# A clamp of 16 norms moved from GpSimd to VectorE in the local attention of a transformer kernel

## The chip, the cores and the metric

The kernel is one program on one core of a Trainium2 chip. The metric is its device time in microseconds, the median of several runs. The profile comes from one execution and shows five engines: TensorE (PE, with PEld for its weight loads), VectorE (DVE), ScalarE (ACT), GpSimd (POOL) and SyncE (SP), which issues the DMAs. Each engine runs its own list of instructions in order, and semaphores tie the lists together.

## The reference

It takes `x` (16 batches of 256 tokens, 128 wide) through four residual blocks, each on a layer norm of `x`: cross attention to a context of 64 tokens, a feed-forward block that itself holds two layers of local attention with an MLP, a second cross attention, and a mixture of eight experts. The change lies in the local attention, which both layers run. Cut to it:

```python
def l2norm(t):
    return t / jnp.clip(jnp.linalg.norm(t, axis=-1, keepdims=True), 1e-12)
...
qkv = h @ wqkv                      # 8 heads of 64
q, k, v = jnp.split(qkv, 3, axis=-1)
q = l2norm(q) * qs
k = l2norm(k) * ksc
q, k = rotary_xpos(q, k)
o = local_attention(q, k, v)        # windows of 64, own and previous
x = x + o.transpose(0, 2, 1, 3).reshape(b, n, INNER) @ wo
```

## The kernel before, in words

The 4096 tokens are T = 32 tiles of 128. The stages (setup, cross attention, local attention, MLP, local attention, MLP, cross attention, experts) stand in one long list of steps; a stage enters the list some T steps after the one before it. Each step calls, for every live stage, one function per engine (`tensor`, `scalar`, `vector`, `gpsimd`, `sync`), and each function writes the instructions of several tiles at different depths of the pipeline: `n = s - 2` means that step s works on tile s - 2. The order within a function is written out by hand, and it is the order in which the engine runs.

In class `Local` a tile (k counts tiles over both layers) goes through these lines, in VectorE's order within a step:

- line 1154 adds the output projection (TensorE, line 962) of tile s - 7 to the residual `y`. Just before it line 1150 takes the reciprocals of the softmax sums of tile s - 5.
- line 1161 sums the squares of q and k of tile s - 2 into 16 sums per token, `stat[:, 32:48]`. The squares come from ScalarE (lines 1075 and 1109).
- line 1167 takes the row maxima of the scores of tile s - 4 from PSUM, and line 1171 multiplies them by the inverse norms, 8 elements per partition, both inputs in `stat` in SBUF.
- line 1178 copies q of tile s - 3 out of PSUM, lines 1123 and 1125 make the two rotary products of k (tile s - 2) and, after lines 1191 and 1197, of q (tile s - 1).

GpSimd's order in a step: line 1221 adds the two rotary products of q (tile s - 2), line 1226 clamps the 16 sums of tile s - 2 to between 1e-24 and 2^48, line 1232 multiplies the exponentials of tile s - 5 by their reciprocals (128x1024), line 1238 adds the rotary products of k, and line 1245 scales them by the inverse norms. ScalarE takes the logarithm of the clamped sums (line 1069), then the squares of q (line 1075), then exp(-0.5 x) of the logarithm (line 1080), two copies (lines 1086, 1093), and the eight exponentials of the softmax with their sums (line 1102), which wait for line 1171; then the squares of k (line 1109). TensorE's mask product (line 976) waits for these exponentials, its transposes of them (line 1040) for line 1232, and its second projection (line 919) for the rotation of k.

`after(eng, sem, count)` waits if the count is positive. `s_ss` counts line 1161, `s_cl` the clamp, `s_mx` lines 1167, 1171 and 1150. Without a wait, an instruction may begin before the one ahead of it on its engine has ended.

Of the kernel before, what the change touches and what calls it, by code (L numbers as in the profile page):

```python
# [12 lines left out]
ALU = mybir.AluOpType  # L13
# [6 lines left out]
T = B * S // P  # L20
# [9 lines left out]
NORM_CAP = 2.0 ** 48  # L30
# [5 lines left out]
UNROLL = 4  # L36
# [63 lines left out]
def after(eng, sem, count):  # L100

    if count > 0:
        eng.wait_ge(sem, count)
# [753 lines left out]
class Local(Phase):  # L857


    def __init__(self, g):  # L860
        super().__init__(g, "a")
        self.mem = g.ctx
        self.s_tab, self.s_z, self.s_h, self.s_hc, self.s_vc, self.s_t, self.s_kc, self.s_s, self.s_en, self.s_et, self.s_o, \
            self.s_oc, self.s_y, self.s_yc, self.s_qk, self.s_v, self.s_sq, self.s_r, self.s_ss, self.s_n, self.s_hr, \
            self.s_wh, self.s_wr, self.s_nq, self.s_qc, self.s_mx, self.s_e, self.s_ec, self.s_rt, self.s_cl = (g.sem(f"a_{i}") for i in (
                "tab", "z", "h", "hc", "vc", "t", "kc", "s", "en", "et", "o", "oc", "y", "yc", "qk", "v", "sq", "r", "ss", "n",
                "hr", "wh", "wr", "nq", "qc", "mx", "e", "ec", "rt", "cl"))
        self.s_d, self.s_vx = [g.sem(f"a_d{i}") for i in range(UNROLL)], [g.sem(f"a_vx{i}") for i in range(4)]
        nt = UPS * 2 * LD
        self.rtab = self.sb("rtab", 2 * nt)  # L870
        self.h = self.many("h", UNROLL, D)
        self.hT, self.hTr = self.many("hT", UNROLL, D, F32R), self.many("hTr", UNROLL, D, F32R)
        self.wqh, self.wqr = self.sb("wqh", 3 * INNER, F32R), self.sb("wqr", 3 * INNER, F32R)
        self.sq = self.sb("sq", 2 * INNER)
        self.rot, self.rot2 = self.many("rot", 2, 2 * INNER), self.sb("rot2", 2 * INNER)
        self.stat = self.many("stat", UNROLL, 64)
        self.banks = []
        for l, (qk, t, a, b, s) in enumerate(((0, 2, 4, 5, 6), (6, 2, 0, 1, 4))):
            self.banks.append([self.bank(f"ps_qk{l}", qk, 2), self.bank(f"ps_t{l}", t, 2), self.bank(f"ps_a{l}", a),
                               self.bank(f"ps_b{l}", b), self.bank(f"ps_s{l}", s, 2)])  # L880
# [168 lines left out]
    def scalar(self, act, l, s):  # L1049
        g = self.g  # L1050
        ps_qk, ps_t, ps_a, ps_b, ps_s = self.banks[l]
        if s == -3:
            if not l:
                settle(act, self.setup.totals())
            act.wait_ge(g.s_aw, g.n_aw * (l + 1))
            act.activation(self.wqh[:, :], g.wqkv[:, :], ACT.Copy).then_inc(self.s_wh, 1)
        n = s - 4
        if 0 <= n < T:
            k = T * l + n
            act.wait_ge(self.s_v, k + 1)  # L1060
            after(act, self.s_o, k - 2)
            act.activation(self.vt[n % UNROLL][:, :], ps_b[:, :], ACT.Copy).then_inc(self.s_vc, 1)
        n = s - 2
        if 0 <= n < T:
            k, t = T * l + n, self.stat[n % UNROLL]
            if l and n == 0:
                act.preload_act_table_set("natural_log_exp_and_others")
            act.wait_ge(self.s_cl, k + 1)
            act.activation(t[:, 32:48], t[:, 32:48], ACT.Ln, scale=2.0 ** ROOT_SHIFT).then_inc(self.s_rt, 1)
        n = s - 1  # L1070
        if 0 <= n < T:
            k = T * l + n
            act.wait_ge(self.s_qk, 2 * k + 1)
            after(act, self.s_ss, k)
            act.activation(self.sq[:, 0:INNER], ps_qk[:, 0:INNER], ACT.Square).then_inc(self.s_sq, 1)
        n = s - 2
        if 0 <= n < T:
            k, t = T * l + n, self.stat[n % UNROLL]
            act.wait_ge(self.s_rt, 2 * k + 1)
            act.activation(t[:, 48:64], t[:, 32:48], ACT.Exp, scale=-0.5).then_inc(self.s_rt, 1)  # L1080
        n = s - 3
        if 0 <= n < T:
            k, u, b = T * l + n, n % 2, n // 2
            act.wait_ge(self.s_t, k + 1)
            after(act, self.s_s, k - 2)
            act.activation(self.kTr[b % 2][:, :].rearrange("p (r t) -> p r t", t=S)[:, :, P * u:P * u + P],
                           ps_t[:, 512:1024].rearrange("p (r t) -> p r t", t=P), ACT.Copy).then_inc(self.s_kc, 1)
        n = s
        if 0 <= n < T:
            k = T * l + n  # L1090
            act.wait_ge(self.s_h, k + 1)
            after(act, self.s_v, k - UNROLL + 1)
            act.activation(self.hT[n % UNROLL][:, :], ps_a[:, 0:P], ACT.Copy).then_inc(self.s_hc, 1)
        n = s - 4
        if 0 <= n < T:
            k, stat = T * l + n, self.stat[n % UNROLL]
            act.wait_ge(self.s_mx, 3 * k + 2)
            after(act, self.s_et, k - 1)
            for i in range(2 * LP):
                e, pair = divmod(i, LP)  # L1100
                root = 48 + 2 * pair + e
                act.activation(self.e[n % 2][:, P * i:P * i + P], ps_s[:, P * i:P * i + P], ACT.Exp, bias=stat[:, 24 + i:25 + i],  # L1102
                               scale=stat[:, root:root + 1], accum_out=stat[:, 8 + i:9 + i]).then_inc(self.s_e, 1)
        n = s - 1
        if 0 <= n < T:
            k = T * l + n
            act.wait_ge(self.s_qk, 2 * k + 2)
            after(act, self.s_ss, k)
            act.activation(self.sq[:, INNER:], ps_qk[:, INNER:], ACT.Square).then_inc(self.s_sq, 1)  # L1109
        n = s - 5  # L1110
        if 0 <= n < T:
            k = T * l + n
            act.wait_ge(self.s_et, k + 1)
            after(act, self.s_o, k - 1)
            act.activation(self.eT[n % 2][:, :], ps_t[:, :], ACT.Copy).then_inc(self.s_ec, 1)  # L1115
# [13 lines left out]
    def vector(self, v, l, s):  # L1129
        g = self.g  # L1130
# [15 lines left out]
        n = s - 5  # L1146
        if 0 <= n < T:
            k, stat = T * l + n, self.stat[n % UNROLL]
            v.wait_ge(self.s_e, 8 * k + 8)
            v.reciprocal(stat[:, 16:24], stat[:, 8:16]).then_inc(self.s_mx, 1)  # L1150
        n = s - 7
# [3 lines left out]
        n = s - 2  # L1155
        if 0 <= n < T:
            k = T * l + n
            v.wait_ge(self.s_sq, 2 * k + 2)
            after(v, self.s_rt, 2 * (k - 4) + 2)
            norms = self.stat[n % UNROLL][:, 32:48]  # L1160
            v.reduce_sum(norms, self.sq[:, :].rearrange("p (h d) -> p h d", d=LD), axis=AX_X).then_inc(self.s_ss, 1)  # L1161
        n = s - 4
        if 0 <= n < T:
            k, stat = T * l + n, self.stat[n % UNROLL]
# [8 lines left out]
        n = s - 3  # L1173
# [18 lines left out]
        n = s  # L1192
# [18 lines left out]
    def gpsimd(self, p, l, s):  # L1211
        g = self.g
        if s == -3 and not l:
            settle(p, self.setup.totals())
            self.clear(p)
            self.mlp.clear(p)
        n = s - 2
        if 0 <= n < T:
            k, r = T * l + n, self.rot[n % 2][:, 0:INNER]
            p.wait_ge(self.s_r, 4 * k + 2)  # L1220
            p.tensor_tensor(r, r, self.rot2[:, 0:INNER], ALU.add).then_inc(self.s_nq, 1)  # L1221
        n = s - 2
        if 0 <= n < T:
            k, norms = T * l + n, self.stat[n % UNROLL][:, 32:48]
            p.wait_ge(self.s_ss, k + 1)
            p.tensor_scalar(norms, norms, 1e-24, NORM_CAP, ALU.max, ALU.min).then_inc(self.s_cl, 1)
        n = s - 5
        if 0 <= n < T:
            k = T * l + n
            p.wait_ge(self.s_mx, 3 * k + 3)  # L1230
            e3 = self.e[n % 2][:, :].rearrange("p (r k) -> p r k", k=P)
            p.tensor_tensor(e3, e3, self.stat[n % UNROLL][:, 16:24].unsqueeze(2).broadcast_to([P, 8, P]), ALU.mult)\  # L1232
                .then_inc(self.s_en, 1)
        n = s - 2
        if 0 <= n < T:
            k, r = T * l + n, self.rot[n % 2][:, INNER:]
            p.wait_ge(self.s_r, 4 * k + 4)
            p.tensor_tensor(r, r, self.rot2[:, INNER:], ALU.add).then_inc(self.s_n, 1)  # L1238
        n = s - 2
        if 0 <= n < T:  # L1240
            k, t = T * l + n, self.stat[n % UNROLL]
            p.wait_ge(self.s_n, 2 * k + 1)
            p.wait_ge(self.s_rt, 2 * k + 2)
            r = self.rot[n % 2][:, INNER:].rearrange("p (h d) -> p h d", d=LD)
            p.tensor_tensor(r, r, t[:, 56:64].unsqueeze(2).broadcast_to([P, LH, LD]), ALU.mult).then_inc(self.s_n, 1)  # L1245
# [476 lines left out]
```

## Time and profile before

| what | value |
|---|---|
| median of 3 runs | 1215.89 us (1212.9 to 1216.38) |
| the profiled execution | 1216.38 us, of which span 1214.6 us |
| PE busy | 1102.7 us (91%) |
| DVE busy | 1030.6 us (85%) |
| ACT busy | 917.9 us (76%) |
| POOL busy | 749.8 us (62%) |
| mean granted TensorE clock | 0.975 |

Span is the time from the first instruction to the last. A busy share is an average over all stages, and matmuls are pipelined, so PE's share says how long it had something in flight, not that it ran at its peak. The local attention stages lie at about 175 to 440 us and 530 to 805 us.

### The profile page before, as it was taken

Reading aid. Unit: us, or ns where it says so; the run is one execution under the profiler, and the core shown is the slowest. Engines: PE = TensorE matmul, PEld = TensorE weight load, DVE = VectorE, ACT = ScalarE, POOL = GpSimd, SP = SyncE. Lnnn points to the kernel's source line nnn. Section 1 sums busy time; section 2 is a strip of 40 time slices with the busy share of each in tenths; the row PEclk is TensorE's granted clock in tenths of the full one; section 3 lists DMA queues with packets and bytes.
Section 4 is the critical chain, followed back from the end, with each engine's and each line's share of the span. In section 5 each row is a group of like instructions: output and inputs, shape, how many; then the busy total and the mean of one; then the engine's idle time right before and its main releaser. Section 6 shows DMA issues by size and latency. Waiting matters only on the chain.

```text
span 1214.6 us, 33606 instructions
## 1 busy us (share of the span) xinstructions
PE 1102.7 (91%) x11412; PEld 924.2 (76%) x11412; DVE 1030.6 (85%) x2339; ACT 917.9 (76%) x2552; POOL 749.8 (62%) x1152
## 2 busy tenths in 40 slices
PE   6899967999999989978999999989989998999996
PEld 4777745777777779966777777778867776799996
DVE  4899967999999967878999999958879998499988
ACT  4889857888888875548888888875568897777772
POOL 4799936766766754446766766744479995344431
PEclk9999988999999999989999999999989999799999
DMA  6000000111111112101112211111100000000000
GB/s 195 20 2 1 4 15 21 27 22 28 27 22 28 23 24 59 36 20 28 27 22 45 79 22 26 23 25 29 26 1 2 2 2 2 3 15 12 14 15 18
DMA packets 62409, 30.80 MB, mean 25 GB/s; under 512 B 46197, under 2 KB 56481, under 8 KB 62242
## 3 DMA queue, kind: packets, MB, share of 16 engines
q1 hardware_dynamic: 59474, 27.15, 9.4%
q8 instruction: 95, 1.56, 0.6%
q10 hardware_dynamic: 2768, 1.51, 0.4%
q14 instruction: 72, 0.59, 0.2%
HBM read 9.77 MB, written 2.10 MB: 10 GB/s over the span
## 4 chain that ended last, share of the span: by engine, by line
PE 50%; DVE 20%; issue 14%; ACT 9%; POOL 5%; DMA 1%; DVEq 0%; SPq 0%; ACTq 0%; POOLq 0%
PE m_ps_y L1511 6%; PE a_ps_a L962 4%; PE a_ps_qk L919 4%; PE a_ps_s L935 4%; PE a_ps_t L1004 4%; DVE a_rot L1125 3%; DVE x_e L691 3%; PE f_ps_y L1298 3%; DVE a_qT L1178 2%; PE f_ps_g L1309 2%; PE a_ps_qk L920 2%; PE a_ps_qk L921 2%; PE f_ps_a L1316 2%; PE m_ps_h L1498 2%; PE m_ps_h L1500 2%
## 5 line engine op out<-in xcount | busy, mean ns | idle before, releaser
L1102 ACT ACTIVATE a_e<-a_ps_s,a_stat 128x128 f32<-128x128 f32 x512 | 226.5, 464 | 8.5 <-DVE a_stat L1171 6.0
L1238 POOL TENSOR_TENSOR a_rot<-a_rot 128x512 f32<-128x512 f32 x64 | 82.6, 1291 | 122.9 <-DVE a_rot L1125 121.1
L1232 POOL TENSOR_TENSOR a_e<-a_e,a_stat 128x1024 f32<-128x1024 f32 x64 | 121.4, 1896 | 10.4 <-DVE a_stat L1150 5.8
L1102 ACT ACTIVATION_READ_ACCUMULATOR a_e<-a_ps_s,a_stat 128x1 f32 x512 | 108.3, 211 | 0.0
L1345 ACT ACTIVATE f_gl<-f_ps_g,vec 128x128 f32<-128x128 f32 (+1 forms) x192 | 55.8, 361 | 58.3 <-PE f_ps_g L1309 58.2
L1221 POOL TENSOR_TENSOR a_rot<-a_rot 128x512 f32<-128x512 f32 x64 | 81.7, 1277 | 17.9 <-DVE a_rot L1125 17.9
L1040 PE MATMUL a_ps_t<-c,a_e 128*128 128x128 f32 x512 | 69.0, 278 | 24.2 <-issue 18.2
L740 DVE TENSOR_REDUCE x_stat<-x_ps_s 128x16 f32<-128x1024 f32 x64 | 77.1, 1205 | 12.5 <-PE x_ps_s L546 12.4
L1123 DVE TENSOR_TENSOR a_rot<-a_ps_qk,a_rtab 128x512 f32<-128x512 f32 x128 | 86.3, 674 | 0.0
L1125 DVE TENSOR_TENSOR a_rot<-a_ps_qk,a_rtab 128x512 f32<-128x512 f32 x128 | 86.3, 674 | 0.0
L919 PE MATMUL a_ps_qk<-a_wqh,a_hT 128*128 128x512 f32 x128 | 64.4, 503 | 21.9 <-DVE a_rot L1125 21.4
L1167 DVE TENSOR_REDUCE a_stat<-a_ps_s 128x8 f32<-128x1024 f32 x64 | 77.8, 1215 | 6.9 <-PE a_ps_s L935 6.9
L1161 DVE TENSOR_REDUCE a_stat<-a_sq 128x16 f32<-128x1024 f32 x64 | 77.4, 1210 | 3.6 <-ACT a_sq L1109 3.4
L1040 PEld LDWEIGHTS a_ps_t<-c,a_e 128*128 128x128 f32 x512 | 55.6, 142 | 31.4 <-issue 23.2
L691 DVE TENSOR_TENSOR x_e<-x_ps_s,x_stat 128x512 f32<-128x512 f32 (+1 forms) x96 | 79.3, 851 | 0.1
L1029 PE MATMUL a_ps_b<-a_eT,a_vt 128*64 128x64 f32 x1536 | 69.3, 226 | 5.6 <-ACT a_eT L1115 5.6
L1115 ACT ACTIVATE a_eT<-a_ps_t 128x1024 f32<-128x1024 f32 x64 | 67.7, 1058 | 5.9 <-PE a_ps_t L1040 5.9
L589 PE MATMUL x_ps_t<-c,x_e 128*128 128x128 f32 x512 | 70.8, 282 | 1.3 <-ACT x_e L652 1.3
L267 POOL TENSOR_SCALAR f_st<-f_st 128x1 f32<-128x1 f32 x64 | 16.0, 251 | 89.2 <-DVE f_st L262 89.1
L962 PEld LDWEIGHTS a_ps_a<-lwo,a_oT 128*128 128x128 f32 x512 | 66.6, 191 | 5.2
L1171 DVE TENSOR_TENSOR a_stat<-a_stat 128x8 f32<-128x8 f32 x64 | 68.6, 1072 | 2.2
L1245 POOL TENSOR_TENSOR a_rot<-a_rot,a_stat 128x512 f32<-128x512 f32 x64 | 66.7, 1043 | 5.0
(204 smaller groups left out, 3694.5 us busy)
## 6 DMA issues: line engine op xcount, KB each, us to landing
a_vx<-a_vt SPq DMA_DIRECT2D x64, 128.0 KB, 2.3
a_h<-y SPq DMA_DIRECT2D x64, 32.0 KB
f_h<-y SPq DMA_DIRECT2D x64, 32.0 KB
out_dram<-x SPq DMA_DIRECT2D x32, 64.0 KB, 1.5
a_h<-y SPq DMA_DIRECT2D x64, 31.8 KB
f_h<-y SPq DMA_DIRECT2D x64, 31.8 KB
w<-in_L_ffn_w_dram SPq DMA_DIRECT2D x2, 768.0 KB, 5.6
x<-in_x_dram SPq DMA_DIRECT2D x1, 768.0 KB, 5.4
```

Source lines behind the costliest of these rows:

```text
L691: v.tensor_tensor(self.e[n % 2][:, at].rearrange("p (h k) -> p h k", k=SC), ps_s[:, at].rearrange("p (h k) -> p h k", k=SC), self.stat[n % ...
L919: pe.matmul(dst, h[:, :], self.wqh[:, lo:lo + 512], start=True, stop=False)
L962: m = pe.matmul(ps_a[:, 0:D], self.oT[n % 2][:, P * pair:P * pair + P], g.lwo[:, D * pair:D * pair + D], start=(pair == 0), stop=(pair == ...
L1040: m = pe.transpose(ps_t[:, P * i:P * i + P], self.e[n % 2][:, P * i:P * i + P], g.ident)
L1102: act.activation(self.e[n % 2][:, P * i:P * i + P], ps_s[:, P * i:P * i + P], ACT.Exp, bias=stat[:, 24 + i:25 + i], scale=stat[:, root:roo ...
L1123: v.tensor_tensor(out1, qk, cos_.unsqueeze(1).broadcast_to([P, LH, LD]), ALU.mult).then_inc(self.s_r, 1)
L1125: v.tensor_tensor(out2.rearrange("p h (o d) -> p h o d", o=2), swapped, sin_.rearrange("p (o d) -> p o d", o=2).unsqueeze(1).broadcast_to( ...
L1161: v.reduce_sum(norms, self.sq[:, :].rearrange("p (h d) -> p h d", d=LD), axis=AX_X).then_inc(self.s_ss, 1)
L1167: v.tensor_reduce(stat[:, 0:8], ps_s[:, :].rearrange("p (r k) -> p r k", k=P), AX_X, ALU.max, negate=True)\
L1221: p.tensor_tensor(r, r, self.rot2[:, 0:INNER], ALU.add).then_inc(self.s_nq, 1)
L1232: p.tensor_tensor(e3, e3, self.stat[n % UNROLL][:, 16:24].unsqueeze(2).broadcast_to([P, 8, P]), ALU.mult)\
L1238: p.tensor_tensor(r, r, self.rot2[:, INNER:], ALU.add).then_inc(self.s_n, 1)
```

## The change

The clamp leaves GpSimd's list and enters VectorE's, right behind the sum of squares that it works on. It waits for that sum's own completion and signals the same semaphore, so the counts of `s_ss` double; the semaphore `s_cl` goes. ScalarE's logarithm waits for the clamp under its new name, and the two squares wait for the same reduction as before, under its new count. Nothing else moves.

```diff
@@ scalar: the logarithm, and both squares
-            act.wait_ge(self.s_cl, k + 1)
+            act.wait_ge(self.s_ss, 2 * k + 2)
             act.activation(t[:, 32:48], t[:, 32:48], ACT.Ln, scale=2.0 ** ROOT_SHIFT).then_inc(self.s_rt, 1)
...
-            after(act, self.s_ss, k)
+            after(act, self.s_ss, 2 * k - 1)
             act.activation(self.sq[:, 0:INNER], ps_qk[:, 0:INNER], ACT.Square).then_inc(self.s_sq, 1)
...
-            after(act, self.s_ss, k)
+            after(act, self.s_ss, 2 * k - 1)
             act.activation(self.sq[:, INNER:], ps_qk[:, INNER:], ACT.Square).then_inc(self.s_sq, 1)
@@ vector
             v.reduce_sum(norms, self.sq[:, :].rearrange("p (h d) -> p h d", d=LD), axis=AX_X).then_inc(self.s_ss, 1)
+            v.wait_ge(self.s_ss, 2 * k + 1)
+            v.tensor_scalar(norms, norms, 1e-24, NORM_CAP, ALU.max, ALU.min).then_inc(self.s_ss, 1)
@@ gpsimd
-        n = s - 2
-        if 0 <= n < T:
-            k, norms = T * l + n, self.stat[n % UNROLL][:, 32:48]
-            p.wait_ge(self.s_ss, k + 1)
-            p.tensor_scalar(norms, norms, 1e-24, NORM_CAP, ALU.max, ALU.min).then_inc(self.s_cl, 1)
```

## Rows read from the trace of the kernel before

**Rows 1.** The page's first line.
```profile
span 1214.6 us, 33606 instructions
```

**Rows 2.** Busy time by window: the first local stage's steady steps; columns named in the first line.
```profile
core 0: us, PE busy (x) PEld busy (x) DVE busy (x) ACT busy (x) POOL busy (x), PEclk, DMA share, GB/s
206.18:429.36 223.18, 209.51 (x2760) 174.51 (x2755) 206.00 (x324) 194.69 (x648) 154.06 (x136) 1.00 0.12 25
```

**Rows 3.** Line 1161 in either stage: count, shortest/median/longest ns, first and last start.
```profile
L1161 DVE TENSOR_REDUCE a_stat<-a_sq x28: 1207/1209/1220, 206.2 to 429.4; 128x16 f32<-128x1024 f32 x28
...
L1161 DVE TENSOR_REDUCE a_stat<-a_sq x29: 1207/1209/1220, 554.3 to 785.6; 128x16 f32<-128x1024 f32 x29
```

**Rows 4.** Timeline of DVE over one step: start us, duration us, instruction, [idle before <-releaser].
```profile
293.51 0.67 DVE L1125 TENSOR_TENSOR a_rot<-a_ps_qk,a_rtab 128x512 f32<-128x512 f32 x1
...
296.88 0.29 DVE L1154 TENSOR_TENSOR y<-a_ps_a,y 128x128 f32<-128x128 f32 x1 [0.59 <-PE a_ps_a L962]
297.09 1.21 DVE L1161 TENSOR_REDUCE a_stat<-a_sq 128x16 f32<-128x1024 f32 x1
298.22 1.21 DVE L1167 TENSOR_REDUCE a_stat<-a_ps_s 128x8 f32<-128x1024 f32 x1
299.46 1.18 DVE L1171 TENSOR_TENSOR a_stat<-a_stat 128x8 f32<-128x8 f32 x1
...
301.77 0.67 DVE L1125 TENSOR_TENSOR a_rot<-a_ps_qk,a_rtab 128x512 f32<-128x512 f32 x1
...
304.36 0.19 DVE L1150 RECIPROCAL a_stat<-a_stat 128x8 f32<-128x8 f32 x1
```

**Rows 5.** Timeline of PE over the same step.
```profile
294.33 0.47 PE L919 MATMUL a_ps_qk<-a_wqh,a_hT 128*128 128x512 f32 x1 [0.17 <-DVE a_rot L1125]
...
296.78 0.41 PE L976 MATMUL a_ps_s<-c 64*64 64x512 bf16 x4
...
301.35 1.06 PE L1040 MATMUL a_ps_t<-c,a_e 128*128 128x128 f32 x8 [0.32 <-issue]
```

**Rows 6.** Timeline of DVE in an early step of the first stage.
```profile
192.58 0.17 DVE L1171 TENSOR_TENSOR a_stat<-a_stat 128x8 f32<-128x8 f32 x1
```

**Rows 7.** Timeline of POOL over the step of rows 4.
```profile
294.27 1.29 POOL L1238 TENSOR_TENSOR a_rot<-a_rot 128x512 f32<-128x512 f32 x1 [1.90 <-DVE a_rot L1125]
295.63 1.04 POOL L1245 TENSOR_TENSOR a_rot<-a_rot,a_stat 128x512 f32<-128x512 f32 x1
296.64 1.28 POOL L1221 TENSOR_TENSOR a_rot<-a_rot 128x512 f32<-128x512 f32 x1
298.39 0.26 POOL L1226 TENSOR_SCALAR a_stat<-a_stat 128x16 f32<-128x16 f32 x1 [0.47 <-DVE a_stat L1161]
298.73 1.90 POOL L1232 TENSOR_TENSOR a_e<-a_e,a_stat 128x1024 f32<-128x1024 f32 x1
```

**Rows 8.** Line 273 as a whole (ns as in rows 3), and one case on DVE and POOL.
```profile
L273 DVE TENSOR_SCALAR f_hn<-f_h,f_st x64: 332/346/1068, 441.3 to 882.9; 128x128 f32<-128x128 f32 x64
...
474.04 1.07 DVE L273 TENSOR_SCALAR f_hn<-f_h,f_st 128x128 f32<-128x128 f32 x1
...
473.87 1.16 POOL L477 TENSOR_TENSOR kT<-kT,mask 128x512 fp32r<-128x512 f32 x1
```

**Rows 9.** Timeline of DVE and POOL in the experts stage.
```profile
1037.38 0.17 DVE L1572 CAST m_rt<-m_ri 128x2 f32<-128x2 uint32 x1
...
1037.31 0.22 POOL L267 TENSOR_SCALAR m_st<-m_st 128x1 f32<-128x1 f32 x1 [0.49 <-DVE m_st L262]
```

**Rows 10.** Timeline of ACT over the step of rows 4.
```profile
298.68 0.22 ACT L1069 ACTIVATE a_stat<-a_stat 128x16 f32<-128x16 f32 x1 [0.74 <-POOL a_stat L1226]
...
300.69 0.46 ACT L1102 ACTIVATE a_e<-a_ps_s,a_stat 128x128 f32<-128x128 f32 x1
...
304.18 0.62 ACT L1109 ACTIVATE a_sq<-a_ps_qk 128x512 f32<-128x512 f32 x1
```

**Rows 11.** Timeline of POOL and DVE at the second stage's fifth tile.
```profile
562.11 1.28 POOL L1221 TENSOR_TENSOR a_rot<-a_rot 128x512 f32<-128x512 f32 x1
...
562.03 1.22 DVE L1161 TENSOR_REDUCE a_stat<-a_sq 128x16 f32<-128x1024 f32 x1 [0.28 <-ACT a_sq L1109]
```

More of the change, by code:

```diff
@@ L864, in __init__ @@
             self.s_oc, self.s_y, self.s_yc, self.s_qk, self.s_v, self.s_sq, self.s_r, self.s_ss, self.s_n, self.s_hr, \
-            self.s_wh, self.s_wr, self.s_nq, self.s_qc, self.s_mx, self.s_e, self.s_ec, self.s_rt, self.s_cl = (g.sem(f"a_{i}") for i in (
+            self.s_wh, self.s_wr, self.s_nq, self.s_qc, self.s_mx, self.s_e, self.s_ec, self.s_rt = (g.sem(f"a_{i}") for i in (
                 "tab", "z", "h", "hc", "vc", "t", "kc", "s", "en", "et", "o", "oc", "y", "yc", "qk", "v", "sq", "r", "ss", "n",
-                "hr", "wh", "wr", "nq", "qc", "mx", "e", "ec", "rt", "cl"))
+                "hr", "wh", "wr", "nq", "qc", "mx", "e", "ec", "rt"))
         self.s_d, self.s_vx = [g.sem(f"a_d{i}") for i in range(UNROLL)], [g.sem(f"a_vx{i}") for i in range(4)]
```

## The prediction

> **What bounds the kernel now.** I first read the span [rows 1]: the profiled execution took 1216.38 us, 1214.6 of it span and 1.8 around it; the runs' median, 1215.89, is 0.5 below. The change touches only the two local attention stages, so next I asked how busy the engines are there [rows 2]: in 223.2 us VectorE works 206.0 (92%), TensorE 209.5 (94%), ScalarE 194.7 (87%), GpSimd 154.1 (69%), at a granted clock of 1.00. No engine is a bound by its share alone, so the stage has to be read as a cycle. Line 1161 runs 28 times from 206.2 to 429.4 us in the first stage: (429.36 - 206.18) / 27 = 8.27 us a step, and 29 times in the second [rows 3]. Every step looks like the one below.
>
> The timeline of VectorE over one step [rows 4] is the main view. Let R be the end of the second rotation product (293.51 + 0.67 = 294.18); one period later it is 302.44, R + 8.26. Between them VectorE stands idle once, 0.59 us, before the residual add of line 1154, which waits for TensorE; everything else is back to back. TensorE waits for R (0.17 us), runs projections and line 962, and releases 1154 at 296.88 [rows 4, 5]. So the cycle is R, TensorE 2.7 us, then VectorE through 1154, 1161, 1167, 1171, 1178 and the rotation to the next R. All VectorE instructions from 1154 on are on the path.
>
> The odd one among them is line 1171: a product of 8 elements that takes 1.18 us. In an early step it takes 0.17 us [rows 6]. GpSimd's timeline [rows 7] tells why: its large multiply of line 1232 runs 298.73 to 300.63, and 1171 ends at 300.64, whatever its start. So VectorE's product of two SBUF tensors is held until GpSimd's instruction is through. At present GpSimd sets the end of 1171, and it starts 1232 late because the clamp of line 1226 stands ahead of it and waits for 1161 (ends 298.30).
>
> **The change part by part.**
>
> *Clamp off GpSimd.* It removes 0.26 us of GpSimd work a step and, more important, a wait ahead of line 1232. What 1232 itself needs, the reciprocal of line 1150, was done in the step before (the one at 304.36 is its twin, 8.27 later). So 1232 now follows 1221 directly: 1221 ends at 296.64 + 1.28 = 297.92; from 1238's end (294.27 + 1.29 = 295.56) to the next start is 0.07, so 1232 runs 297.99 to 299.89, 0.74 earlier [rows 7].
>
> *Clamp onto VectorE, between 1161 and 1167.* It waits for 1161's own completion: 1161 ends 298.30, and 1171, which waits likewise for 1167, starts 0.03 after its end (299.43, 299.46), so the clamp is ready at about 298.33 [rows 4]. GpSimd's 1232 has then been running for 0.34 us. Is a one-input VectorE instruction in SBUF held as 1171 is? The rows before show no clamp there, but two relatives. The normalization of line 273 (TENSOR_SCALAR, 128x128 float32, one tensor in SBUF) usually takes 0.33 to 0.35 us; started at 474.04 under a GpSimd multiply that runs 473.87 to 475.03, it takes 1.07 and ends 475.11, 0.08 after GpSimd [rows 8]. The 2-element CAST of line 1572 ends 1037.55, 0.02 after the GpSimd instruction it started under (1037.53) [rows 9]. Reductions are not held: 1161 runs in its usual 1.21 us over the end of 1221 [rows 4, 7]. So I take the clamp as held: it ends between 299.89 + 0.02 and 299.89 + 0.08, and I take 299.93, nearer to the CAST, as 16 elements are.
>
> The Trainium skill, page "SBUF — State Buffer", section "Who interferes with whom", says that `tensor_scalar` can enter a mode that takes both port pairs, that such an instruction and a GpSimd one exclude each other for the whole instruction, and that one with a single SBUF input outside those modes contends with nothing. "VectorE: DVE Perf Modes", section "Mode 2×_2P", asks for SBUF operands and an even outermost dimension; the clamp has 16. By that rule the sum is the held one below; by the page's other clause (one input, no such mode) it would be that of rival A. The CAST and line 273 side with the first.
>
> *What is late next.* Line 1167 starts 0.08 before its forerunner's end (298.22 against 298.30), so at 299.85 instead of 298.22, and takes 1.21 to 301.06. Line 1171 starts 0.03 later and is now free: GpSimd has ended 1232 and has nothing until R, so it takes 0.17 and ends 301.26 [rows 4, 6]. Before it ended 300.64. From there to R nothing changes. **The step becomes 0.62 us longer: 8.27 to 8.89 us.** With the bounds of the hold (0.02 and 0.08) it is 0.60 to 0.66. Had the clamp not been held it would occupy VectorE for 0.03 + 0.17 - 0.08 = 0.12 (0.17 from the free product; GpSimd needs 0.26 for it, a higher bound of 0.21) [rows 6, 7].
>
> *Does it feed back?* GpSimd's chain after R is 1238, 1245, 1221, 1232, all without a later wait, so its end stays at R + 5.71. VectorE's own way to the clamp, R + 4.15, is 1.56 us shorter and has that much slack; the new cycle is GpSimd 5.7 plus VectorE 3.2.
>
> *ScalarE waits for the clamp (line 1069).* Behind its logarithm stand the squares, the copies and the eight exponentials of line 1102. The logarithm moves from 298.68 to about 299.98. The first exponential follows it after 2.01 us now, which holds some waiting, so it comes at 301.99 at the latest; line 1109 follows after 3.49 and ends 0.62 later, 306.10 at the latest [rows 10]. Line 1161 of the next step is due at 297.09 + 8.89 = 305.98. Up to 0.12 late, inside the 1.56 of slack. The reciprocal of line 1150 waits for the exponentials (about 305.5) and lies in the idle time before 1154 (now 305.77); TensorE's mask product of line 976 waits for them too and is due at 296.78 + 8.89 = 305.67 [rows 5]. Hidden at nothing; if that cover were gone each 0.1 us would cost 5.7 us. The changed counts on the squares' waits name the same reduction as before, nothing. A semaphore less, nothing.
>
> *How many steps.* 28 + 29 have 1232 ahead of the clamp if the present phases hold. One doesn't: at 562 us line 1221 ends 563.39 and 1161 already 563.25 [rows 11], so the clamp may slip in first. The other seven, at the heads of the stages, have no 1232 under the clamp, or a later one; there the clamp costs up to 0.2 each, mostly in VectorE's idle time, under 1 us. I count 57 times 0.62 = 35.3 us (0.60: 34; 0.66: 38). **1216.38 + 35.3 = 1251.7; against the median 1251.**
>
> **The rivals.**
>
> *A, the clamp is not held.* Then 1167 starts about 298.34, 1171 is held only to 299.89 + 0.02 = 299.91, 0.73 earlier than now, and the kernel is faster. But TensorE is next: of its 8.27 us a step only 0.17 is a wait for R, and 0.32 more stands before line 1040 [rows 5]. The gain is 0.17 a step, 10 us: 1206; at most 0.49, 28 us: 1187. For it: 1171 is the only VectorE instruction now held in these stages. Against it: rows 8 and 9. It decides if a held time is missing at 16 elements.
>
> *B, the clamp gets in first.* If GpSimd starts 1232 over 0.34 us later than I count, VectorE takes its turn first and 1232 waits: the clamp ends about 298.50, 1232 runs 298.57 to 300.47, 1171 ends 300.49 instead of 300.64, 0.15 less a step and within TensorE's 0.17: 8.6 us, 1207. Against it: the gaps between GpSimd's instructions are 0.07 when they aren't waiting.
>
> *C, the pace isn't GpSimd's.* If 1171's length has another cause that stays, the clamp costs just its place on the path, 0.12 to 0.21 for 64 steps: 8 to 13 us, 1224 to 1229. Against it: 1171 ends with 1232 to 0.02 us.
>
> **How the numbers follow.** Held 0.82 (its own range 1243 to 1262: 0.5 to 0.8 us a step); A 0.09; B 0.05; C 0.04. The range goes from 1228, inside C's 1224 to 1229, to 1262, which holds about 0.8. Under 0.3% (3.6 us) a measurement can't tell from no change. Faster 0.12 (A and most of B), same 0.02, slower 0.86 (held and C).
>
> **What would show it.** In the changed kernel's trace: the clamp on VectorE lasting 1.5 to 1.6 us in 56 or so of 64 cases and ending with GpSimd's 1232; 1232 starting 0.07 after 1221; 1171 at 0.17 us in the steady steps; line 1161 every 8.89 us; ScalarE's wait before 1069 up from 0.74 to some 1.5 us; the MLP and cross attention stages unchanged. Wrong if the clamp takes 0.2 us with 1232 running, if 1232 starts after it, or if ScalarE's later start keeps 1161 waiting by more than 1.5 us, when the step would be longer than 8.89.

## The result and the profile after

The changed kernel is slower: median 1245.62 us against 1214.6, ratio 1.0248 with a 95% interval of 1.0218 to 1.028, which is 26 to 34 us. One run of the four, at 1346.53 us with a granted clock of 0.74, counts in the median but not in the ratio; the other three lie between 1243.13 and 1247.11 us at a clock of 0.97. The two profiled spans differ by 1241.3 - 1214.6 = 26.7 us, the low end of that interval: the profiled run before was the slowest of its four. The prediction was 1251, 35 us more than before.

The first local stage, by the line of the sum of squares: 28 cases from 205.7 to 441.4 us, so 8.73 us a step on average, and 8.74 in the steady steps, against 8.27 [rows 3].

```profile
L1161 DVE TENSOR_REDUCE a_stat<-a_sq x28: 1207/1209/1221, 205.7 to 441.4; 128x16 f32<-128x1024 f32 x28
```

The stage by windows (columns as in [rows 2]). TensorE did the same work as in [rows 2]; VectorE's busy time rose from 206.0 to 217.9 us, and the stretch from 223.2 to 235.7.

```profile
205.70:441.40 235.70, 209.66 (x2764) 174.52 (x2759) 217.89 (x351) 186.39 (x648) 147.23 (x110) 1.00 0.11 24
```

VectorE over one step, the answer to [rows 4] (start, duration, instruction). The lines have moved: 1163 is the new clamp, 1169 the row maxima (1167 before), 1173 the product of 8 elements (1171 before), 1180 the copy of q (1178 before).

```profile
292.49 0.29 DVE L1154 TENSOR_TENSOR y<-a_ps_a,y 128x128 f32<-128x128 f32 x1 [0.58 <-PE a_ps_a L962]
292.70 1.21 DVE L1161 TENSOR_REDUCE a_stat<-a_sq 128x16 f32<-128x1024 f32 x1
293.95 1.45 DVE L1163 TENSOR_SCALAR a_stat<-a_stat 128x16 f32<-128x16 f32 x1
295.31 1.21 DVE L1169 TENSOR_REDUCE a_stat<-a_ps_s 128x8 f32<-128x1024 f32 x1
296.56 0.17 DVE L1173 TENSOR_TENSOR a_stat<-a_stat 128x8 f32<-128x8 f32 x1
296.64 0.68 DVE L1180 COPY a_qT<-a_ps_t 128x512 f32<-128x512 f32 x1
...
297.84 0.68 DVE L1125 TENSOR_TENSOR a_rot<-a_ps_qk,a_rtab 128x512 f32<-128x512 f32 x1
```

GpSimd beside it, the answer to [rows 7]; 1229 is the large multiply (1232 before).

```profile
292.24 1.28 POOL L1223 TENSOR_TENSOR a_rot<-a_rot 128x512 f32<-128x512 f32 x1
293.47 1.90 POOL L1229 TENSOR_TENSOR a_e<-a_e,a_stat 128x1024 f32<-128x1024 f32 x1
298.60 1.29 POOL L1235 TENSOR_TENSOR a_rot<-a_rot 128x512 f32<-128x512 f32 x1 [3.23 <-DVE a_rot L1125]
```

The multiply ends at 293.47 + 1.90 = 295.37 and the clamp at 293.95 + 1.45 = 295.40. Of the 64 clamps 55 took over 1 us. The product of 8 elements, 1.18 us before, is down to 0.17: the hold has moved from one VectorE instruction to another that stands earlier, with 1.25 us of maxima still to come behind it.

Two of TensorE's rows, the answer to [rows 5], and ScalarE's logarithm, the answer to [rows 10]. TensorE's idle time ahead of line 1040 has grown from 0.32 to 0.78 us and is now put down to VectorE's copy of q; ScalarE waits 1.86 us for the clamp, 0.74 before.

```profile
297.43 1.07 PE L1040 MATMUL a_ps_t<-c,a_e 128*128 128x128 f32 x8 [0.78 <-DVE a_qT L1180]
298.67 0.47 PE L919 MATMUL a_ps_qk<-a_wqh,a_hT 128*128 128x512 f32 x1 [0.17 <-DVE a_rot L1125]
...
295.43 0.22 ACT L1069 ACTIVATE a_stat<-a_stat 128x16 f32<-128x16 f32 x1 [1.86 <-DVE a_stat L1163]
```

The trace also holds a natural experiment. Near the head of the second stage the phases differ (VectorE, then GpSimd, in one step and in the next):

```profile
568.10 1.43 DVE L1163 TENSOR_SCALAR a_stat<-a_stat 128x16 f32<-128x16 f32 x1
...
576.32 0.17 DVE L1163 TENSOR_SCALAR a_stat<-a_stat 128x16 f32<-128x16 f32 x1
...
567.59 1.90 POOL L1229 TENSOR_TENSOR a_e<-a_e,a_stat 128x1024 f32<-128x1024 f32 x1
...
576.35 1.90 POOL L1229 TENSOR_TENSOR a_e<-a_e,a_stat 128x1024 f32<-128x1024 f32 x1
```

Where the multiply started 0.51 us ahead of the clamp, the clamp took 1.43; where the clamp started 0.03 ahead of the multiply, it took 0.17.

### The profile page after: what moved, and what is told of

It reads as the page before. It is cut to its first block, busy times and chain, and to the rows that moved or that the text cites. A ratio compares the mean times of both kernels' runs of the same rounds, so it can differ in the third digit from the quotient of the medians.

```text
span 1241.3 us, 33606 instructions
## 1 busy us (share of the span) xinstructions
PE 1102.4 (89%) x11412; PEld 923.9 (74%) x11412; DVE 1059.5 (85%) x2403; ACT 901.3 (73%) x2552; POOL 731.8 (59%) x1088
## 4 chain that ended last, share of the span: by engine, by line
PE 39%; DVE 30%; issue 17%; ACT 10%; POOL 3%; DVEq 1%; DMA 0%; ACTq 0%; POOLq 0%
PE m_ps_y L1508 6%; DVE a_stat L1169 6%; DVE a_stat L1161 6%; PE a_ps_a L962 4%; DVE a_rot L1125 3%; DVE x_e L691 3%; PE f_ps_y L1295 3%; DVE a_rot L1123 3%; PE f_ps_g L1306 3%; PE a_ps_qk L919 2%; PE f_ps_a L1313 2%; ACT a_e L1102 2%; PE m_ps_h L1495 2%; ACT x_e L652 2%; PE m_ps_h L1497 2%
## 5 line engine op out<-in xcount | busy, mean ns | idle before, releaser
L1102 ACT ACTIVATION_READ_ACCUMULATOR a_e<-a_ps_s,a_stat 128x1 f32 x512 | 117.1, 229 | 0.0
L1069 ACT ACTIVATE a_stat<-a_stat 128x16 f32<-128x16 f32 x64 | 13.8, 216 | 110.2 <-DVE a_stat L1163 110.0
L1163 DVE TENSOR_SCALAR a_stat<-a_stat 128x16 f32<-128x16 f32 x64 | 84.3, 1317 | 2.2
L545 PE MATMUL x_ps_s<-x_khl,x_qhh 128*128 128x512 f32 x128 | 58.4, 456 | 13.0 <-DVE x_e L691 12.1
```

Source lines behind the costliest of these rows:

```text
L1163: v.tensor_scalar(norms, norms, 1e-24, NORM_CAP, ALU.max, ALU.min).then_inc(self.s_ss, 1)
```

## The experiments

Theory H is the prediction's: the clamp on VectorE is held while GpSimd's multiply runs, and the hold lies on the path. Rival W: the clamp's 1.45 us are its own. Rival S: what costs is ScalarE's later start. All medians below stand against the kernel before on the same chip (1216.6 us in the first four, 1216.2 in the other four).

**A reduction in the clamp's place.**

```diff
-            v.tensor_scalar(norms, norms, 1e-24, NORM_CAP, ALU.max, ALU.min).then_inc(self.s_ss, 1)
+            v.tensor_reduce(norms, norms.unsqueeze(2), AX_X, ALU.max).then_inc(self.s_ss, 1)
```

> In the changed kernel the clamp on VectorE is replaced by a reduction over an axis of length 1 (same 16 elements, same place, same waits; it copies and does not clamp). Theory H (the clamp is held by GpSimd's multiply, and only a two-port form is): the new instruction takes about 0.2 us, the product behind the maxima is held to the end of GpSimd's multiply, and the step falls from 8.74 us to what TensorE allows, 8.1 (at least 7.8): 1205 us, at the lowest 1187. Rival W (the clamp's 1.45 us is the cost of a small instruction that waits for its forerunner): 1.4 us stays and the time with it, 1244 us. Rival S (the harm is ScalarE's later start and not VectorE's hold): the start moves with the hold, so it would give the H time too; S shows only where the two part, in the kernel that waits on GpSimd.

Measured: 1175.69 us, ratio 0.9654 (0.9618 to 0.9689): 3.5% faster than before, over 5% faster than the changed kernel. VectorE, GpSimd and TensorE over one step:

```profile
303.13 1.22 DVE L1161 TENSOR_REDUCE a_stat<-a_sq 128x16 f32<-128x1024 f32 x1
304.38 0.17 DVE L1163 TENSOR_REDUCE a_stat<-a_stat 128x16 f32<-128x16 f32 x1
304.47 1.22 DVE L1169 TENSOR_REDUCE a_stat<-a_ps_s 128x8 f32<-128x1024 f32 x1
...
303.89 1.90 POOL L1229 TENSOR_TENSOR a_e<-a_e,a_stat 128x1024 f32<-128x1024 f32 x1
...
306.98 1.09 PE L1040 MATMUL a_ps_t<-c,a_e 128*128 128x128 f32 x8
307.92 0.47 PE L919 MATMUL a_ps_qk<-a_wqh,a_hT 128*128 128x512 f32 x1
```

The instruction runs in 0.17 us under the running multiply, with the same wait, size and place. W falls. (This reduction only copies; it shows the hold and is no substitute for the clamp.) But the step is 7.58 us, below the 7.8 I had called TensorE's least: no idle time stands ahead of either TensorE row any more, and between 226 and 400 us TensorE is busy for 173.86 of 174.00 us.

**The clamp twice.**

```diff
             v.tensor_scalar(norms, norms, 1e-24, NORM_CAP, ALU.max, ALU.min).then_inc(self.s_ss, 1)
+            v.wait_ge(self.s_ss, 3 * k + 2)
+            v.tensor_scalar(norms, norms, 1e-24, NORM_CAP, ALU.max, ALU.min).then_inc(self.s_ss, 1)
```

> The changed kernel with the clamp done twice in a row on VectorE, each waiting for the one before. Theory H: the first is held to the end of GpSimd's multiply, the second finds GpSimd idle and costs 0.03 + 0.17 - 0.08 = 0.12 us, up to 0.17, in 64 steps: 8 to 11 us more than the changed kernel, 1252 to 1256 us. Rival W (1.45 us is the instruction's own): 1.4 us more in each of 57 steps, 80 us, about 1324.

Measured: 1257.46 us, ratio 1.0326 (1.0295 to 1.0357), so 0.8% over the changed kernel's 1.0248. VectorE:

```profile
307.41 1.46 DVE L1163 TENSOR_SCALAR a_stat<-a_stat 128x16 f32<-128x16 f32 x1
308.90 0.17 DVE L1165 TENSOR_SCALAR a_stat<-a_stat 128x16 f32<-128x16 f32 x1
308.99 1.22 DVE L1171 TENSOR_REDUCE a_stat<-a_ps_s 128x8 f32<-128x1024 f32 x1
```

The same instruction, with the same wait, takes 1.46 us under the multiply and 0.17 behind it. A free one costs the path 0.21 us, not the 0.12 I had worked out: with one clamp the maxima start 0.09 ahead of its end (295.31 against 295.40), with the second they start 0.12 behind the first's end (308.99 against 308.87).

**The multiply waits for the clamp.**

```diff
             p.wait_ge(self.s_mx, 3 * k + 3)
+            p.wait_ge(self.s_ss, min(2 * k + 8, 2 * T * (l + 1)))
```

> The changed kernel with one wait more: GpSimd's 128x1024 multiply waits for VectorE's clamp of the same step. Theory H with turns (who starts first keeps the other out): the clamp takes 0.17 us, the multiply starts about 0.1 after it, ends about 0.15 earlier than in the kernel before the change, and holds VectorE's product of 8 elements till then, as before the change: a step of 8.1 to 8.27 us, 1205 to 1215 us. Rival W: the clamp keeps its 1.45 us and the multiply comes later still: over 1270 us.

Measured: 1211.14 us, ratio 0.9957 (0.994 to 0.9974). One wait more, and the loss is gone. VectorE and GpSimd:

```profile
305.57 0.17 DVE L1163 TENSOR_SCALAR a_stat<-a_stat 128x16 f32<-128x16 f32 x1
305.66 1.22 DVE L1169 TENSOR_REDUCE a_stat<-a_ps_s 128x8 f32<-128x1024 f32 x1
306.91 0.90 DVE L1173 TENSOR_TENSOR a_stat<-a_stat 128x8 f32<-128x8 f32 x1
...
305.89 1.90 POOL L1230 TENSOR_TENSOR a_e<-a_e,a_stat 128x1024 f32<-128x1024 f32 x1 [0.75 <-DVE a_stat L1163]
```

The clamp is free, and the product behind the maxima is held again, to 307.81, against the multiply's end at 307.79. The step is 8.19 us. Rival B had been priced at 0.15 less than 8.27; it was 0.08.

**No clamp at all** (it is left out on both engines).

```diff
-            v.wait_ge(self.s_ss, 2 * k + 1)
-            v.tensor_scalar(norms, norms, 1e-24, NORM_CAP, ALU.max, ALU.min).then_inc(self.s_ss, 1)
```

> The changed kernel without any clamp (it is left out on both engines; the logarithm waits for the sum of squares). Theory H: nothing is held but the product of 8 elements, to the end of GpSimd's multiply at R + 5.6, so VectorE would allow a step of about 7.5 us and TensorE sets it: 8.1 us if its 0.32 us ahead of the transposes stays, 7.8 if not, 1187 to 1205 us, and within 3 us of the reduction in place of the clamp. If small instructions on VectorE's path were what costs, it would lie 8 us or more below that one.

Measured: 1174.4 us, ratio 0.9647 (0.9617 to 0.9678), a step of 7.58 us: the same as with the unheld reduction. So in the changed kernel the whole distance to 1175 us is the hold, and a free instruction at this place costs nothing, as TensorE then sets the step.

**Fifteen elements.**

```diff
-            v.tensor_scalar(norms, norms, 1e-24, NORM_CAP, ALU.max, ALU.min).then_inc(self.s_ss, 1)
+            v.tensor_scalar(norms[:, 0:15], norms[:, 0:15], 1e-24, NORM_CAP, ALU.max, ALU.min).then_inc(self.s_ss, 1)
```

> The changed kernel with 15 of the 16 sums clamped (the sixteenth is left unclamped). [...] If an odd count keeps the instruction off the second port it takes 0.17 us and the time is that of the reduction in its place, 1176 us; if it doesn't, the clamp is held for 1.45 us as before and the time is the changed kernel's, 1244 us.

Measured, one run: 1246.31 us, and the clamp is held all the same:

```profile
L1163 DVE TENSOR_SCALAR a_stat<-a_stat x12: 1449/1459/1471, 249.5 to 346.0; 128x15 f32<-128x15 f32 x12
```

An odd count is no way out.

**GpSimd's order alone** (the kernel before, its clamp moved behind its multiply).

```diff
@@ gpsimd, kernel before: this block moves behind the block of the multiply
-        n = s - 2
-        if 0 <= n < T:
-            k, norms = T * l + n, self.stat[n % UNROLL][:, 32:48]
-            p.wait_ge(self.s_ss, k + 1)
-            p.tensor_scalar(norms, norms, 1e-24, NORM_CAP, ALU.max, ALU.min).then_inc(self.s_cl, 1)
         n = s - 5
...
+            p.wait_ge(self.s_ss, k + 1)
+            p.tensor_scalar(norms, norms, 1e-24, NORM_CAP, ALU.max, ALU.min).then_inc(self.s_cl, 1)
```

> The kernel before with one thing moved: GpSimd does its clamp behind the 128x1024 multiply instead of ahead of it. VectorE gets no new instruction and the multiply ends 0.85 us earlier, but the logarithm gets its input at R + 6.0, later than in the changed kernel (R + 5.65). Theory H alone (only what VectorE is held for counts): the product behind the maxima ends at R + 5.6, TensorE sets the step at its 7.57 us, 1176 us. Rival S (ScalarE's later start costs too): logarithm, exponentials, squares of k, next sum of squares take 5.5 us from R + 6.0, so 1161 starts at R + 11.5; with 1161, 1167, 1171 and the rotation behind it twice the step is 15.85 us, 7.93 a step, 1196 us. If the release of the multiply is worth nothing: 1216 us.

Measured: 1203.27 us, ratio 0.9888 (0.9869 to 0.9906). So half of the change, without any work on VectorE, is a gain of 13 us, and not the 42 us that the kernel without any clamp gains (1174.4 against 1216.6). Rival S is real here. VectorE and ScalarE over two steps:

```profile
302.88 1.22 DVE L1161 TENSOR_REDUCE a_stat<-a_sq 128x16 f32<-128x1024 f32 x1
...
311.38 1.22 DVE L1161 TENSOR_REDUCE a_stat<-a_sq 128x16 f32<-128x1024 f32 x1
...
318.94 1.22 DVE L1161 TENSOR_REDUCE a_stat<-a_sq 128x16 f32<-128x1024 f32 x1
...
305.88 0.21 ACT L1069 ACTIVATE a_stat<-a_stat 128x16 f32<-128x16 f32 x1 [1.63 <-POOL a_stat L1233]
...
310.70 0.65 ACT L1109 ACTIVATE a_sq<-a_ps_qk 128x512 f32<-128x512 f32 x1
```

The logarithm at 305.88 is 5.5 us ahead of the next sum of squares (305.88, squares of k end 311.35, 1161 at 311.38), and steps of 8.50 and 7.56 us alternate: a late logarithm delays the next sum, which doesn't delay the next logarithm, as GpSimd's multiply sets that one. Their mean, 8.03, stands against 7.93 expected, and 1203 us against 1196.

**The clamp behind the maxima** (the changed kernel; all work done).

```diff
@@ vector: out of its place behind the sum of squares, and in behind the row maxima
+            v.wait_ge(self.s_ss, 2 * k + 1)
+            v.tensor_scalar(norms, norms, 1e-24, NORM_CAP, ALU.max, ALU.min).then_inc(self.s_ss, 1)
```

> The changed kernel with the clamp two places later on VectorE, behind the row maxima (line 1167 of the kernel before) instead of ahead of them; all work is done. Theory H: the clamp is ready at about R + 5.2 and held only to R + 5.65 instead of from R + 4.2, so 1.0 us of the hold is filled with the maxima. The logarithm keeps its late start at R + 5.7. With ScalarE's chain (rival S) the step is (5.7 + 5.5 + 1.13 + 1.5 + 1.9) / 2 = 7.85 us, 1191 us; without it TensorE's 7.57, 1176 us. If the place of the clamp doesn't matter (the 1.45 us is its own): 1244 us.

Measured: 1198.79 us, ratio 0.9848 (0.9822 to 0.9873); a step of 7.97 us, 7.85 expected. VectorE, then ScalarE, TensorE and the end of the multiply (303.83 + 1.90 = 305.73):

```profile
303.52 1.22 DVE L1161 TENSOR_REDUCE a_stat<-a_sq 128x16 f32<-128x1024 f32 x1
304.65 1.22 DVE L1167 TENSOR_REDUCE a_stat<-a_ps_s 128x8 f32<-128x1024 f32 x1
305.78 0.17 DVE L1173 TENSOR_SCALAR a_stat<-a_stat 128x16 f32<-128x16 f32 x1
...
305.98 0.21 ACT L1069 ACTIVATE a_stat<-a_stat 128x16 f32<-128x16 f32 x1 [1.10 <-DVE a_stat L1173]
...
303.14 0.41 PE L976 MATMUL a_ps_s<-c 64*64 64x512 bf16 x4 [0.33 <-ACT a_e L1102]
...
303.83 1.90 POOL L1235 TENSOR_TENSOR a_e<-a_e,a_stat 128x1024 f32<-128x1024 f32 x1
```

The clamp is free at this place, 0.05 us behind the multiply. What is left is ScalarE's loop: 1161 to the logarithm takes 305.98 - 303.52 = 2.46 us, the logarithm to the next 1161 5.5, together the 7.97.

**The floor inside the logarithm.** No clamp instruction; ScalarE adds the floor as the logarithm's bias. The upper cap is left out; the reference has none.

```diff
-            act.activation(t[:, 32:48], t[:, 32:48], ACT.Ln, scale=2.0 ** ROOT_SHIFT).then_inc(self.s_rt, 1)
+            act.activation(t[:, 32:48], t[:, 32:48], ACT.Ln, bias=g.floor, scale=2.0 ** ROOT_SHIFT).then_inc(self.s_rt, 1)
```

> No clamp instruction on any engine: the floor of 1e-24 is added inside ScalarE's logarithm as its bias, and the upper cap of 2^48 is left out. Theory H: the same time as without any clamp, 1174 us, a step of 7.57 us set by TensorE, since the bias costs the logarithm nothing it hasn't room for. If the bias made the logarithm slow or late by over 0.2 us, ScalarE would show it as more than 5 us.

Measured: 1175.05 us, ratio 0.9656 (0.9638 to 0.9674). The logarithm takes 0.31 us instead of 0.22 and that is hidden. This version beats both kernels.

```profile
306.75 0.31 ACT L1069 ACTIVATE a_stat<-a_stat,small 128x16 f32<-128x16 f32 x1
```

## Why the prediction was right, and where it was off

*The clamp is held by GpSimd's multiply: shown.* In the changed kernel it ends 0.03 us after the multiply (0.04 was taken), 1.45 us a piece. The reduction in its place runs in 0.17 us under the multiply. The second clamp, the wait added on GpSimd, the place behind the maxima and the step at 576 us each take the overlap away in another way, and each time 0.17 us is left. The Trainium skill, page "SBUF — State Buffer", section "Who interferes with whom", has whoever starts first keep the other out for its whole instruction. For the clamp behind the multiply the traces agree; where the clamp has a lead of 0.03 us it isn't held, but the multiply, which then starts 0.14 us before the clamp's end, keeps its usual 1.90 us, so no run shows GpSimd kept out.

*One of the two relatives was misread.* I took the CAST of line 1572 as held because it ended 0.02 us after a GpSimd instruction [rows 9]. It took 0.17 us there and never took longer than 0.19, even when it started under a GpSimd instruction of 0.55 us. In the trace before:

```profile
L1572 DVE CAST m_rt<-m_ri x32: 151/160/185, 1037.4 to 1197.6; 128x2 f32<-128x2 uint32 x32
...
1060.91 0.16 DVE L1572 CAST m_rt<-m_ri 128x2 f32<-128x2 uint32 x1
1060.97 0.34 DVE L273 TENSOR_SCALAR m_h<-x,m_st 128x128 f32<-128x128 f32 x1
...
1060.89 0.55 POOL L1608 TENSOR_SCALAR m_rt<-c,m_rt 128x8 f32<-128x8 f32 x1
```

The same rows qualify line 273, the other relative. It is held in 11 cases, under GpSimd's TENSOR_TENSOR of 128x512 or 128x384 or its CAST of 64x512, and ends 0.07 to 0.09 us after them; in 21 cases in the experts stage it starts under line 1608 and is over, unheld, before that instruction ends. So the hold depends on GpSimd's instruction too; by what property isn't shown. For line 1608 the rule of the whole instruction isn't borne out, and the measurement decides. What is left of the ground for a held clamp is line 273, under large GpSimd instructions, and line 1171, and that the end taken from the CAST came so close is in part luck.

*1171 falls to 0.17 us, and VectorE's path grows by the maxima behind the hold: shown.*

*The size: 35 us forecast, 26.7 us between the traces, 30 by the ratio.* The step that was mis-sized is the start of the multiply. I let it begin 0.07 us behind line 1221, the gap between 1238 and 1245 [rows 7]. But 1245 waits for 1238's result, and the multiply doesn't wait for 1221's: it starts at 293.47, 0.05 ahead of 1221's end (293.52; 1221 is line 1223 in the new kernel). That is 0.12 us a step, and the rest of the step is 0.03: 8.74 us instead of 8.89. Over 57 steps 0.15 us is 8.6 us, which is the distance from 35.3 to 26.7. The right row stood in the same group: 1221 itself starts 0.03 ahead of 1245's end.

*ScalarE's later start hides in slack: right for the changed kernel, by little.* The first exponential follows the logarithm after 296.77 - 295.43 = 1.34 us, below the 2.01 I allowed at most, and neither line 1150 nor line 976 shows a wait for it. In the two kernels in which the hold is gone but the logarithm comes late, ScalarE's loop sets the step, at 8.03 and 7.97 us.

*Rival A's price was wrong by a factor of four.* An unheld instruction gives 1175 us, not 1206, nor the 1187 that I called the most. Two errors. I thought the 0.32 us ahead of line 1040 [rows 5] might stay, since the view ascribes it to no engine. It ends with VectorE's copy of q. In the trace before:

```profile
300.57 0.68 DVE L1178 COPY a_qT<-a_ps_t 128x512 f32<-128x512 f32 x1
...
302.59 0.47 PE L919 MATMUL a_ps_qk<-a_wqh,a_hT 128*128 128x512 f32 x1 [0.18 <-DVE a_rot L1125]
```

The copy ends 301.25 and the row of line 1040 starts 0.10 later; in the trace after, 297.32 and 0.11. So all of TensorE's idle time hung on VectorE. And idle times ahead of matmuls read too low. From the first 1040 to the next 919 it was 301.35 to 302.59, 1.24 us, with 0.18 shown as idle; without a wait it is 0.94 (306.98 to 307.92), so 0.30 was lost. The step of 7.58 us is 0.69 below 8.27, and the rows show 0.49.

*An unheld clamp costs 0.12 us: it is 0.21*, as the second clamp shows; the overlap of the pair that it parts is lost too. *Rival B* came out at 1211 for 1207. *Rival C* is excluded: in the changed kernel the product of 8 elements, no longer under the multiply, takes 0.17 us.

## What to carry to other kernels

Before moving a small instruction from GpSimd to VectorE, look at what GpSimd will be running when it starts: an instruction worth 0.17 us cost 1.45 here, and a wait that gives it its turn, a place behind the next long instruction, or doing its work inside another instruction took that away. Freeing an engine from a wait also moves its next long instruction forward, into whatever its neighbour does then. And price a rival's gain from start-to-start times, with every short unexplained idle time traced to the instruction that ends just ahead of it.

## What the runs showed of the hardware

- A TENSOR_SCALAR of 128x16 or 128x15 float32 in SBUF on VectorE is held to 0.03 us after the end of a GpSimd multiply that started before it (1.45 us instead of 0.17, 1.46 with 15 elements); a TENSOR_REDUCE of the same 16 elements is not (0.17).
- Not every GpSimd instruction holds: under a 128x8 TENSOR_SCALAR of 0.55 us a VectorE TENSOR_SCALAR of 128x128 takes its usual 0.34 us, where a 128x512 TENSOR_TENSOR of 1.16 us held it to 1.07 [rows 8].
- A lead of 0.03 us decides: with it the clamp runs in 0.17 us, and the multiply behind it keeps its 1.90.
- Of two independent GpSimd instructions the second starts 0.03 to 0.05 us ahead of the first one's end (1245 and 1221 before, 1223 and 1229 after); of two dependent ones (1238 and 1245) it starts 0.07 behind it.
